# Scatter of scaled values as two one-pass products of a rounded part and its remainder, in a graph network kernel

## The diff under test

`scatter` becomes fp32r. VectorE writes a rounded copy `vs_hi` of each scaled value, GpSimd computes the remainder `vs_lo = vs - vs_hi`, and TensorE multiplies both by `scatter` into the same sum. The transposition of the second half's weights moves from the fourth to the third step of TensorE's `rows`, and VectorE makes its first two rounded copies inside the softmax chain.

```diff
-    scatter = sb("all", "scatter", [P, ET, T])
+    scatter = sb("all", "scatter", [P, ET, T], F32R)
...
+    vs_hi = [sb("edges", f"vs_hi{i}", [P, 2 * ET, D], F32R) for i in range(2)]
+    vs_lo = [sb("edges", f"vs_lo{i}", [P, 2 * ET, D], F32R) for i in range(2)]
...
 # GpSimd
-        def rows(i, par):
-            if valid(i):
-
-                ge(pool, yt_ps, i - 1)
-                nc.gpsimd.tensor_tensor(vs[par][:, :, :].rearrange("p g (h d) -> p (g h) d", h=NH),
...
+        def scaled(i, par):
+
+            ge(pool, yt_ps, i - 1)
+            nc.gpsimd.tensor_tensor(vs[par][:, :, :].rearrange("p g (h d) -> p (g h) d", h=NH),
...
+        def scaled_low(i, par):
+            pool.wait_ge(vs_high, i + 1)
+            nc.gpsimd.tensor_tensor(vs_lo[par][:, :, :], vs[par][:, :, :], vs_hi[par][:, :, :].bitcast(F32),
+                                    ALU.subtract).then_inc(vs_split, 1)
...
-        rows(0, 0)
-        rows(1, 1)
+        for i in range(2):
+            scaled(i, i)
+
         with pool.Fori(2, NK // 2 - 1, 2) as i:
-            rows(i, 0)
-            rows(i + 1, 1)
+            for m in range(2):
+                scaled_low(i + m - 2, m)
+                scaled(i + m, m)
...
         with pool.Fori(NK // 2, NK - 1, 2) as i:
...
+            for m in range(2):
+                scaled_low(i + m - 2, m)
+                scaled(i + m, m)
+        for i in range(NK - 2, NK):
+            scaled_low(i, i % 2)
...
 # VectorE
+        def scaled_high(i, par):
+            dve.wait_ge(vs_ready, i + 1)
+            nc.vector.tensor_copy(vs_hi[par][:, :, :], vs[par][:, :, :]).then_inc(vs_high, 1)
+
+        row_scores(1)
+        scaled_high(0, 0)
+        maxima(1)
+        scaled_high(1, 1)
+        for part in (exp_sums, reciprocals, weights, attn_of):
             part(1)
...
         def rows(i, par):
+            if valid(i) and not (isinstance(i, int) and i < 2):
+                scaled_high(i, par)
             if valid(i - 4):
...
 # TensorE
-                pe.wait_ge(vs_ready, i)
+                pe.wait_ge(vs_split, i)
                 ge(pe, yt_ready, i - 2)
                 for b in range(2):
-                    for j in range(ET):
-                        last = mm(ps_y[1 - par][:, b * T:(b + 1) * T], vs[1 - par][:, b * ET + j, :], scatter[:, j, :],
-                                  j == 0, j == ET - 1)
+                    n = 0
+                    for part in (vs_hi[1 - par], vs_lo[1 - par]):
+                        for j in range(ET):
+                            last = mm(ps_y[1 - par][:, b * T:(b + 1) * T], part[:, b * ET + j, :], scatter[:, j, :],
+                                      n == 0, n == 2 * ET - 1)
+                            n += 1
                 last.then_inc(yt_ps, 1)
...
-            if isinstance(i, int) and i == 3:
+            if isinstance(i, int) and i == 2:
                 turn_weights(1)
```

More of the change, by code:

```diff
@@ L254, in build @@
     soft_dve, soft_act, soft_pe = sem("soft_dve"), sem("soft_act"), sem("soft_pe")
-    vs_ready = sem("vs_ready")
+    vs_ready, vs_high, vs_split = sem("vs_ready"), sem("vs_high"), sem("vs_split")
     yt_ps, yt_ready = sem("yt_ps"), sem("yt_ready")
@@ L487, in _ @@
         attn_k = attn[:, :, :, :].rearrange("p (k b) j h -> p k (b j h)", b=2)
-        def rows(i, par):
-            if valid(i):
-                ge(pool, yt_ps, i - 1)
-                nc.gpsimd.tensor_tensor(vs[par][:, :, :].rearrange("p g (h d) -> p (g h) d", h=NH),
-                                        values[:, bass.ds(i, 1)].rearrange("p k g (h d) -> p (k g h) d", h=NH),
-                                        attn_k[:, bass.ds(i, 1), :].rearrange("p k g -> p (k g)").unsqueeze(2)
-                                        .to_broadcast([P, 2 * ET * NH, DH]), ALU.mult).then_inc(vs_ready, 1)
+        def scaled(i, par):
+            ge(pool, yt_ps, i - 1)
+            nc.gpsimd.tensor_tensor(vs[par][:, :, :].rearrange("p g (h d) -> p (g h) d", h=NH),
+                                    values[:, bass.ds(i, 1)].rearrange("p k g (h d) -> p (k g h) d", h=NH),
+                                    attn_k[:, bass.ds(i, 1), :].rearrange("p k g -> p (k g)").unsqueeze(2)
+                                    .to_broadcast([P, 2 * ET * NH, DH]), ALU.mult).then_inc(vs_ready, 1)
+        def scaled_low(i, par):
+            pool.wait_ge(vs_high, i + 1)
+            nc.gpsimd.tensor_tensor(vs_lo[par][:, :, :], vs[par][:, :, :], vs_hi[par][:, :, :].bitcast(F32),
+                                    ALU.subtract).then_inc(vs_split, 1)
         pool.wait_ge(soft_dve, SOFT_ATTN[0])
         pool.wait_ge(v_ready, NK // 2)
-        rows(0, 0)
-        rows(1, 1)
+        for i in range(2):
+            scaled(i, i)
         with pool.Fori(2, NK // 2 - 1, 2) as i:
-            rows(i, 0)
-            rows(i + 1, 1)
+            for m in range(2):
+                scaled_low(i + m - 2, m)
+                scaled(i + m, m)
         pool.wait_ge(soft_dve, SOFT_ATTN[1])
@@ L961, in _ @@
         attn_of(0)
-        for part in (row_scores, maxima, exp_sums, reciprocals, weights, attn_of):
+        def scaled_high(i, par):
[6 more added lines that the diff above has]
+        for part in (exp_sums, reciprocals, weights, attn_of):
             part(1)
         def rows(i, par):
+            if valid(i) and not (isinstance(i, int) and i < 2):
+                scaled_high(i, par)
             if valid(i - 4):
```

## The program it belongs to

```python
def _L1_gnn_ref(H, W_lin, W_val, a, W_out, A0, src, dst):   # H: 32 x 256 x 128, 256 edges, 4 heads
    ...
    attn = ex / denom[src]
    Vt = Xv[:, dst].transpose(1, 0, 2, 3)
    Y = jax.ops.segment_sum(attn[..., None] * Vt, src, num_segments=n)
    Y = Y.transpose(1, 0, 2, 3).reshape(bt, n, d)
    return Y @ W_out.T
x = _layernorm(x + _L0_gnn_ref(...))
x = _layernorm(x + _L1_gnn_ref(x, ...))
```

## Baseline

| What | Before |
|---|---|
| median of three runs | 515.93 us |
| span of the profiled execution | 513.2 us |
| TensorE busy | 461.2 us (90%) |
| VectorE busy | 382.2 us (74%) |
| ScalarE busy | 309.3 us (60%) |
| GpSimd busy | 194.6 us (38%) |
| granted TensorE clock, 457 to 462 us | 0.66 |
| granted TensorE clock, 462 to 500 us | 1.00 |

### Profiler output for the unedited kernel

The page is one execution under the profiler, slowest core; times in us unless marked ns, Lnnn a source line. Parts: engine busy times, 40 slices in busy tenths (PEclk is TensorE's granted clock), DMA queues, the critical chain, the costliest instruction groups (busy, mean ns, idle before and its releaser), DMA issues. The chain is left out here.

```text
span 513.2 us, 7673 instructions
## 1 busy us (share of the span) xinstructions
PE 461.2 (90%) x2418; PEld 386.3 (75%) x2418; DVE 382.2 (74%) x721; ACT 309.3 (60%) x446; POOL 194.6 (38%) x151
## 2 busy tenths in 40 slices
PE   6999996998799799899999899999279999988992
PEld 5999995766578587678889588887158888977992
DVE  2777776578638648858767548888799999678886
ACT  4667655777645544745345633355867886634897
POOL 3444565255634334243132366444032322123430
PEclk9999999999899899999999999999579999989998
DMA  6612210000000000000000000000122210000223
GB/s 197 196 60 61 51 52 1 1 1 0 0 1 0 0 0 0 0 1 0 2 1 1 0 1 0 1 0 0 42 61 63 63 61 1 0 1 1 86 102 140
DMA packets 8520, 16.06 MB, mean 31 GB/s; under 512 B 1456, under 2 KB 1840, under 8 KB 8240
## 3 DMA queue, kind: packets, MB, share of 16 engines
q1 hardware_dynamic: 8496, 15.75, 9.7%
HBM read 11.56 MB, written 4.19 MB: 31 GB/s over the span
## 5 line engine op out<-in xcount | busy, mean ns | idle before, releaser
L568 ACT ACTIVATE gate<-ps,bias_gate 128x1024 f32<-128x1024 f32 (+1 forms) x115 | 118.4, 1083 | 48.8 <-PE ps L1014 45.9
L847 DVE TENSOR_TENSOR gate<-gate,tanh_c 128x1024 f32<-128x1024 f32 (+1 forms) x31 | 44.6, 1438 | 65.1 <-ACT tanh_c L591 64.4
L1014 PE MATMUL ps<-hT_hi,wl_hi 128*128 128x512 f32 (+2 forms) x230 | 75.2, 409 | 14.6 <-ACT gate L568 11.6
L591 ACT ACTIVATE tanh_c<-cell 128x1024 f32<-128x1024 f32 (+1 forms) x32 | 32.9, 1029 | 75.3 <-DVE cell L843 60.5
L464 POOL TENSOR_TENSOR h_rec_lo<-gate,h_rec_hi 128x1024 fp32r<-128x1024 f32 (+1 forms) x16 | 44.6, 2785 | 83.6 <-DVE h_rec_hi L850 83.6
L468 POOL TENSOR_TENSOR hT_lo<-gate,hT_hi 128x512 f32 (+2 forms) x30 | 48.0, 1622 | 74.2 <-DVE hT_hi L853 74.2
L1014 PE MATMUL ps<-hT_hi,wl_lo 128*128 128x512 f32 (+2 forms) x230 | 73.6, 402 | 0.0
L1014 PE MATMUL ps<-hT_lo,wl_hi 128*128 128x512 f32 (+2 forms) x230 | 69.5, 402 | 0.6 <-POOL hT_lo L468 0.6
L1014 PEld LDWEIGHTS ps<-hT_hi,wl_hi 128*128 128x128 f32 x230 | 42.0, 191 | 30.2 <-ACT gate L568 10.9
L1014 PEld LDWEIGHTS ps<-hT_lo,wl_hi 128*128 128x128 f32 x230 | 43.7, 193 | 12.3 <-POOL hT_lo L468 1.3
L1014 PEld LDWEIGHTS ps<-hT_hi,wl_lo 128*128 128x128 f32 x230 | 44.0, 193 | 10.9
(11 more groups left out here) (162 smaller groups left out, 993.0 us busy)
## 6 DMA issues: line engine op xcount, KB each, us to landing
xs<-in_x SPq DMA_DIRECT2D x32, 256.0 KB, 2.6
out<-res SPq DMA_DIRECT2D x14, 256.0 KB, 2.0
wl_raw<-in_WihT SPq DMA_DIRECT2D x1, 1024.0 KB, 5.0
wl_raw<-in_WhhT SPq DMA_DIRECT2D x1, 1024.0 KB, 5.3
out<-res_last SPq DMA_DIRECT2D x2, 256.0 KB, 2.0
adjT_raw<-in_adjT SPq DMA_DIRECT2D x1, 256.0 KB, 2.8
adj_raw<-in_adj SPq DMA_DIRECT2D x1, 256.0 KB, 2.8
layers_raw<-in_layers SPq DMA_DIRECT2D x1, 192.5 KB, 3.9
```

The source lines that it names most:

```text
L568: nc.scalar.activation(flat(gate[g][par], nw), ps[:, 2 * g:2 * g + 2, 0:nw * HB], GATE_FUNC[g], bias=bias_gate[:, p - 1, r:r + 1]).then_in ...
L591: nc.scalar.activation(flat(tanh_c[par], st["nw"]), flat(cell[cell_slot(st, par)], st["nw"]), ACT.Tanh).then_inc(tanh_ready, 1)
L847: nc.vector.tensor_tensor(go, go, flat(tanh_c[par], nw), ALU.mult).then_inc(h_ready, 1)
L1014: return nc.tensor.matmul(out_, lhsT, rhs, start=start, stop=stop, skip_group_check=True)
```

## Forecast, written ahead of the run

GpSimd and TensorE waiting in turn, about 3.85 us a pair, bound the stage: scatter 2 near 470.5, twelve turns to 516.7, last add 524.5, plus 7.3 gives near 532, rounded up to 536 us, range 529 to 549.

## Timing with the edit

Run time went up by 4.4%.

| What | Before | After |
|---|---|---|
| median of the runs | 515.94 us (515.62 to 516.23, 4 runs) | 538.19 us (537.5 to 539.14, 4 runs) |
| ratio to before | 1 | 1.044 (95% interval 1.0418 to 1.0461) |
| span of the profiled execution | 513.2 us | 537.3 us |
| TensorE busy | 461.2 us | 461.5 us |
| VectorE busy | 382.2 us | 399.9 us |

A forecast was written before the change was run, and what follows sets the result against it.

The forecast's parts named there:

- The ring: End of kernel, 16 pairs: GpSimd subtract, TensorE scatter, GpSimd scale wait in turn, about 3.85 us a pair against 2.62.
- The sizes of its steps: Per pair: subtract 1.29 us, hand over 0.15, scatter 1.1, hand back 0.2, scale 1.05; one-pass products start 0.12 apart.
- The start: Remainder of pair 2 waits for VectorE, in its softmax chain until about 468.5 us, so scatter 2 starts near 470.5.
- The clock: Lower TensorE clock, above the forecast time: at half speed the scatter's extra microsecond adds about 11 us.
- It adds a VectorE copy, which has room: The pairs' stage: VectorE was taken to have room for the added copy; no time was given for it.
- The end of the sum: After scatter 15, VectorE's last adds, 2.2 us apart, the last at about 524.5 us where it was 505.86.
- The last stretch: Kernel's end, behind VectorE's last add: stays at 7.3 us, so the span is near 532.
- The allowance on top: Rounding up from near 532 to 536 us for VectorE and GpSimd slowing one another.
- The way to the other side: If GpSimd got a pair ahead, VectorE's pace, about 2.6 us a pair, leaves 514 us; faster had chance 0.05.

## Review

### Why the prediction was right

The prediction was 536 us (529 to 549) with 0.93 on slower; the kernel took 538.19 us, where the kernel before took 515.94. The main cause that it named is the main cause measured: the change took away the pair by which GpSimd ran ahead. Remainder i-2 was put right in front of the scaling of pair i, and that scaling waited for scatter i-2, which needs the remainder. Subtract, scatter and scale thus follow one another in a ring of 3.85 us, where TensorE alone had set 2.62.

- **The ring.** The forecast was 3.85 us a turn; the trace shows 3.82 to 3.88 in eight of the twelve turns between scatter 2 and scatter 14 (the scatters of pairs 2 and 14). With GpSimd free to scale ahead and all added work kept, the kernel took 528.0 us, 10.2 less. In the kernel before, with one wait tightened so that GpSimd had no lead and nothing added, it took 526.4 us against 515.3. Taking the lead away costs time and giving it back saves time, so the cause is shown.
- **The sizes of its steps.** The subtract was forecast at 1.29 us and took 1.26; the one-pass products start 0.12 us apart, as forecast from the first stage. In the turn from 484.64 us the scatter took 1.21 us to its last record (forecast 1.1), the hand back to GpSimd 0.27 (0.2) and the hand over to TensorE 0.13 (0.15). The forecast's steps add up to 3.79 us and not to 3.85. That the total met the trace this closely is luck: the difference made up for steps sized too short.
- **The start.** Scatter 2 was expected near 470.5 and came at 471.53. The profiled execution reached the softmax weights 0.96 us later than the one before, ahead of the stage that changed; counted from there the forecast was right to 0.1 us. The start is a large part of the loss: 8 us of the 24.1 by which the span grew fall between the arrival of these weights and scatter 3, and 16.0 in the eleven turns behind it. The earlier transposition of the second half's weights did not by itself hold scatter 2 back in the changed kernel: TensorE still waited 2.56 us for remainder 2 behind it. It cost time once GpSimd ran ahead and the copy stood on ScalarE. TensorE then stood 5.22 us for VectorE's softmax, though scatter 2 had its data about 1 us into that wait, and moving the transposition back behind the fourth step took 526.8 us to 522.7. On the changed kernel alone this was not run.
- **The clock.** The prediction put half clock into the range and not into the sum. Four of the twelve turns ran at it, at 4.7 us, 3.4 us more in all. It was neither absent nor present throughout.
- **"It adds a VectorE copy, which has room": the step that missed.** The copy was priced as if alone. It took 0.39 to 0.43 us alone and 1.27 to 1.47 beside GpSimd's work, and with it VectorE was busy for 11.1 of 12 us. That isn't what paced the changed kernel: with the copy moved to ScalarE, VectorE fell to 6.2 of 12 us and the time only from 538.2 to 535.7. But it adds about 1 us ahead of the last adds, and once the ring is opened VectorE is the next limit, at 3.2 us a pair.
- **The end of the sum.** The last add was expected at 524.5 and came at 529.91. The 5.4 us are the late start (1.0), the turns at half clock (3.4) and the last copy, which took 1.47 us right ahead of the last adds (1.0). The last stretch behind it took 7.4 us, forecast 7.3. The sum thus gave a span of 532 us where 537.3 was measured, 5.3 too little.
- **The allowance on top.** The 4 us from 532 to 536 were named for VectorE and GpSimd slowing one another. But 532 was a span and 536 a time, and in the kernel before the time (515.94) stood 2.7 us above the span (513.2). That difference has no term in the prediction. It is luck that an allowance named for one thing covered another, and brought the number within 2.2 us.
- **The way to the other side.** The forecast had 514 us for a kernel where GpSimd got ahead after all. With it made to run ahead the kernel took 528.0, so this was too good. It counted 2.6 us a pair for VectorE, and that is its own work: where GpSimd had nothing left to scale, a pair took 2.59 us. Beside GpSimd's scaling the small `shift` operation took 0.79 to 0.95 us for 0.16, and a pair 3.26 on average. And scatter 3 started 18.4 us behind the softmax weights' arrival, where it had been 11.4.

The 22 us break down by the runs, one edit upon another, each counted over the kernel before in its own round: 9.6 for the ring (22.3 to 12.7), 1.2 for the copy on VectorE (to 11.5), 4.8 for the earlier transposition (to 6.7). The ring's share includes the turns at half clock, which went with it. Of the 6.7 us that remain, the traces show 4.5 in the eleven turns from scatter 3 to scatter 14 (3.04 us each against 2.63) and 2.5 between the arrival of the softmax weights and scatter 3; no run took them apart further. On the other side of the scale there was little to win: with only the rounded part scattered and no copy or subtract, the kernel took 512.9 us against 516.0. TensorE then waited for ScalarE's copy of the sum, with ScalarE busy for 15.8 of 18 us and VectorE for 15.4.

### What to carry to other kernels

When an engine's work for pair i gets a second step, write down what each of its waits is for, in the order in which the engine runs them: a wait for a consumer placed right behind the step that feeds this consumer turns a pipeline into a ring, whatever the busy shares say. The wait belongs to the instruction that really overwrites what the consumer reads; here that was the rounded copy and no longer the scaled values, and moving the wait from the scaling to the copy was worth 10 us. And before a stage's busiest engine is relieved, read how close the next two are: here halving the scatter's products outright won 3 us.

### What the runs showed of the hardware

A VectorE instruction can be held up by GpSimd for the length of GpSimd's instruction. The rounded copy of 128x512 from SBUF to SBUF took 0.39 us where it ran while GpSimd was idle, and 1.27 us where it started 0.27 us into a GpSimd subtract of 1.26 and ended 0.28 us behind it. The tiny `shift` operation (128x4, two inputs in SBUF) took 0.16 us alone and up to 1.24 us beside GpSimd (with GpSimd running ahead and the copy on ScalarE), while the add that reads PSUM (0.65 to 0.69 us) and the statistics (0.84) kept their times. The hold-up lengthens the turn by its own size: with GpSimd running ahead and the copy on VectorE a pair took 2.59 us with a `shift` of 0.16, and 3.22 with one of 0.79. The page "SBUF — State Buffer" of the Trainium skill says so in "Who interferes with whom": VectorE and GpSimd share a port pair, a VectorE copy in a two-port mode, or a VectorE instruction with two SBUF inputs beside a GpSimd one that reads SBUF, needs it, and whichever comes second is fully blocked until the first is done. The trace agrees, with 1.27 us for 0.39.

TensorE's granted clock stood at the lower level (0.50, that is 1.2 GHz) from 462 us of the changed kernel to about 479.5; in the first 8 us of this TensorE was busy for 3.61. It fell to the lower level again near 490 and near 514 us, for six to seven microseconds each. The turns ahead of either fall were 3.8 to 3.9 us long with TensorE waiting for up to 1.8 us at a time, and so were those from 500 to 512 us, where the clock stayed at 1.00 with TensorE busy for only 6.3 of 12 us.
